# One-hot column copied during the first transposition of a recurrent step; stores of gate inputs and result cut by rows

### Which function is being tuned?

```python
def step(carry, xt):                       # 625 steps, one node each
    h, c = carry
    gates = xt @ Wx + h @ Wh + b           # i, f, o, g: 4 x 512
    c = sigmoid(f) * c + sigmoid(i) * tanh(g)
    h = sigmoid(o) * tanh(c)
    return (h, c), h
...
return x                                   # result, 625 x 512 float32
```

### Which lines change?

- ACT copies the one-hot column of step t+1 at the start of step t's gate work, as soon as `ls_full[0]` says that the first sum of step t is complete; before, it did so after the tanh of cell half 0.
- Each store of a `gate_inputs` tile is two transfers, of 112 and of 13 rows. The waits count accordingly.
- The result is stored tile by tile as each tile is complete, again as 112 and 13 rows; before, in one transfer at the end.
- The four blanking memsets of the recurrence's sums are issued on DVE among the last four gate-input pieces rather than after them.

```diff
+ROW_SPLIT = ((0, 112), (112, R))
...
                         sp.wait_ge(*made("L1f.gxlow", 4 * t + 4))
-                        sp.dma_start(gx_d[t * R:(t + 1) * R, :, :], gx_parts[t % 2][0:R, :, :]).then_inc(gx_out[t % 2], 16)
+                        for a, b in ROW_SPLIT:
+                            sp.dma_start(gx_d[t * R + a:t * R + b, :, :], gx_parts[t % 2][a:b, :, :]
+                                         ).then_inc(gx_out[t % 2], 16)
...
-            sp.wait_ge(*half_done(last))
-            sp.dma_start(io["out"].rearrange("(t p) f -> p t f", p=R), X[0:R, :, :]).then_inc(out_done, 16)
-            sp.wait_ge(out_done, 16)
+            for t in range(NT):
+                sp.wait_ge(*evacd("L3f.y7", t))
+                for a, b in ROW_SPLIT:
+                    sp.dma_start(io["out"][t * R + a:t * R + b, :], X[a:b, t, :]).then_inc(out_done, 16)
+            sp.wait_ge(out_done, 32 * NT)
...
                     if t >= 2 and j == 0:
-                        act.wait_ge(gx_out[t % 2], 16 * (t // 2))
+                        act.wait_ge(gx_out[t % 2], 32 * (t // 2))
...
                 def pick_step(t):
+                    act.wait_ge(ls_full[0], t)
                     nc.scalar.activation(picked[:, :], pick[:, bass.ds(t, 1)], ACT.Copy).then_inc(ls_picked, 1)
 
                 def step(t, last=False):
+                    if not last:
+                        pick_step(t + 1)
                     gates(0, t)
                     cell(0, t)
-                    if not last:
-                        pick_step(t + 1)
                     gates(1, t)
                     cell(1, t)
                     keep(t)
                 act.wait_ge(*made("sort.consts"))
-                pick_step(0)
+                nc.scalar.activation(picked[:, :], pick[:, 0:1], ACT.Copy).then_inc(ls_picked, 1)
...
                     if i >= 2:
                         gx_low(i - 2)
+                    home = (first["L1f.gx"][0] + i) % SLOTS
+                    if i >= 4 * NT - SLOTS and home % 2 == 0:
+                        dve.wait_ge(*evacd("L1f.gx", i))
+                        for f in range(2):
+                            V.memset(ls_sum[home // 2][f], 0.0).then_inc(ls_blank, 1)
...
-                for u in range(2):
-                    for f in range(2):
-                        V.memset(ls_sum[u][f], 0.0).then_inc(ls_blank, 1)
```

More of the change, by code:

```diff
@@ L537, in gate_inputs @@
                         sp.wait_ge(*made("L1f.gxlow", 4 * t + 4))
-                        sp.dma_start(gx_d[t * R:(t + 1) * R, :, :], gx_parts[t % 2][0:R, :, :]).then_inc(gx_out[t % 2], 16)
+                        for a, b in ROW_SPLIT:
+                            sp.dma_start(gx_d[t * R + a:t * R + b, :, :], gx_parts[t % 2][a:b, :, :]
+                                         ).then_inc(gx_out[t % 2], 16)
                         if t == 0:
-                            sp.wait_ge(gx_out[0], 16)
+                            sp.wait_ge(gx_out[0], 32)
                             for g in range(3):
                                 gx_load(sp, g, gx_first)
-                    sp.wait_ge(gx_out[0], 48)
-                    sp.wait_ge(gx_out[1], 32)
+                    sp.wait_ge(gx_out[0], 96)
+                    sp.wait_ge(gx_out[1], 64)
                     for g in range(3, GX_HOMES):
@@ L668, in _ @@
                 pool.wait_ge(pad_out, 32)
-                pool.wait_ge(gx_out[0], 48)
-                pool.wait_ge(gx_out[1], 32)
+                pool.wait_ge(gx_out[0], 96)
+                pool.wait_ge(gx_out[1], 64)
                 pool.wait_ge(ls_turned[1], GX_FROM[2] + 2)
```

### What did one profiled run look like?

How to read it: one execution, slowest core, us unless ns; L and a number is a source line. 1 busy time by engine, 2 the same in 40 slices (tenths; PEclk the granted TensorE clock), 3 DMA queues, 4 the chain that set the end, 5 groups by cost and what they waited for, 6 DMA issues and landing times.

```text
span 4733.9 us, 136928 instructions
## 1 busy us (share of the span) xinstructions
PE 4430.5 (94%) x53052; PEld 2175.6 (46%) x53052; DVE 2338.7 (49%) x10628; ACT 1799.4 (38%) x7133; POOL 361.7 (8%) x351
## 2 busy tenths in 40 slices
PE   9878898899999999999999999899989998799998
PEld 7445554344444333444444333333346745555554
DVE  6324314566666666666666666566632524611111
ACT  0010111566666444666666444444431511111111
POOL 0000001000000222000000221012210001000000
PEclk9998899999999999999999999999998989789999
DMA  2000102520000000000000000000003312011111
GB/s 70 27 31 28 43 27 84 168 89 0 9 0 0 2 2 4 1 0 0 0 0 1 2 2 5 0 1 1 1 25 79 73 37 74 30 45 63 62 55 37
DMA packets 49386, 139.42 MB, mean 29 GB/s; under 512 B 25236, under 2 KB 33195, under 8 KB 37911
## 3 DMA queue, kind: packets, MB, share of 16 engines
q1 hardware_dynamic: 39065, 113.72, 7.2%
q0 software_dynamic: 10208, 24.08, 2.6%
HBM read 114.92 MB, written 22.60 MB: 29 GB/s over the span
## 4 chain that ended last, share of the span: by engine, by line
PE 83%; DVE 8%; ACT 5%; issue 3%; DMA 1%; POOL 0%; DVEq 0%; ACTq 0%; POOLq 0%
PE PS L1001 38%; PE PS L719 31%; PE PS L995 5%; PE PS L1057 3%; DVE ls_turn L1971 3%; PE PS L805 2%; ACT ls_th L1399 2%; ACT ls_gate L1392 1%; DVE ls_pr L1979 1%; DMA gate_inputs<-BUF 1%; PE PS L750 1%; PE PS L1135 1%; ACT picked L1408 1%; PE PS L1185 1%; PE PS L1125 1%
## 5 line engine op out<-in xcount | busy, mean ns | idle before, releaser
L1001 PE MATMUL PS<-BUF,ls_hid 128*1 128x256 f32 x40000 | 2272.1, 379 | 0.0
L1001 PEld LDWEIGHTS PS<-BUF,ls_hid 128*1 128x1 f32 x40000 | 930.4, 84 | 1096.1 <-DVE ls_hid L1998 141.5
L1971 DVE STREAM_TRANSPOSE ls_turn<-PS 128x192 f32<-128x192 f32 x1250 | 474.2, 379 | 515.1 <-PE PS L1001 515.1
L1399 ACT ACTIVATE ls_th<-ls_pr 128x1 f32<-128x1 f32 x2500 | 600.4, 287 | 144.8 <-DVE ls_pr L1979 35.0
L719 PE MATMUL PS<-ring,BUF 128*125 128x512 f32 (+1 forms) x1440 | 619.2, 589 | 23.1 <-DVE BUF L1722 5.8
L719 PE MATMUL PS<-BUF,ring 128*128 128x512 f32 (+1 forms) x2176 | 599.2, 437 | 2.3 <-ACT BUF L1280 1.4
L1392 ACT ACTIVATE ls_gate<-ls_turn 128x6 f32<-128x6 f32 x1250 | 265.4, 212 | 826.8 <-DVE ls_turn L1971 826.8
L1998 DVE SCALAR_TENSOR_TENSOR ls_hid<-ls_gate,ls_th 128x1 f32<-128x1 f32 x2500 | 371.5, 160 | 250.3 <-ACT ls_th L1399 214.8
L719 PEld LDWEIGHTS PS<-BUF,ring 128*128 128x128 f32 x2176 | 332.4, 192 | 275.8 <-issue 273.7
L719 PEld LDWEIGHTS PS<-ring,BUF 128*125 128x125 f32 x1440 | 270.6, 190 | 352.8 <-issue 333.1
L1288 ACT ACTIVATE BUF<-PS,cols 128x625 f32<-128x625 f32 x130 | 101.5, 782 | 625.4 <-PE PS L719 622.5
(11 more groups left out here) (311 smaller groups left out, 3073.8 us busy)
## 6 DMA issues: line engine op xcount, KB each, us to landing
cell_bias<-BUF SPq DMA_DIRECT2D x5, 2441.4 KB
BUF<-cell_bias POOLq DMA_DIRECT2D x5, 2441.4 KB, 14.8
ring<-in_L_wo SPq DMA_DIRECT2D x11, 1024.0 KB, 4.8
ring<-in_L_wi SPq DMA_DIRECT2D x8, 1024.0 KB, 4.9
ring<-in_L_wg SPq DMA_DIRECT2D x8, 1024.0 KB, 4.8
ring<-in_L_wout SPq DMA_DIRECT2D x8, 1024.0 KB, 4.8
gate_inputs<-BUF SPq DMA_DIRECT2D x5, 1500.0 KB
BUF<-in_L_wh SPq DMA_DIRECT2D x4, 1024.0 KB, 12.8
```

Source lines behind the costliest of these rows:

```text
L1001: ins = nc.tensor.matmul(ls_sum[u][f][32 * q:32 * q + 1, :].rearrange("p (j n) -> p j n", j=4), ls_hid[:, c:c + 1], ls_half[:, q, c, :, f, :],
L1399: nc.scalar.activation(ls_th[:, f, c:c + 1], ls_pr[:, f, c:c + 1], ACT.Tanh, scale=0.5, bias=ls_pr[:, f, 2 + c:3 + c]).then_inc(ls_tanh[f], 1)
L1971: V.transpose(ls_turn[:, f, 2:8, :], ls_sum[u][f][:, 64:256].rearrange("p (g n) -> p g n", g=6)).then_inc(ls_turned[f], 1)
```

### How fast was the old version?

| | us |
|---|---|
| time, median of 3 (4726.86 to 4728.31) | 4727.78 |
| the profiled execution: its own time / its span | 4735.63 / 4733.9 |
| L1001 matmuls of the recurrence, x40000: busy | 2272.1 |
| L995 seeding, weight loads, x5000: idle before, released by ACT `picked` L1408 | 318.6 |
| L995 seeding, matmuls: idle before, released by ACT `picked` L1408 | 94.8 |
| L1971 transposition on DVE, x1250: idle before, released by PE | 515.1 |
| result store: bytes / mean rate while it runs | 1.28 MB / about 127 GB/s |

### What happened to the run time?

The kernel now needs 0.82% less time.

| | before | after |
|---|---|---|
| time, median of 4, us | 4727.32 (4726.35 to 4728.31) | 4688.82 (4685.73 to 4689.78) |
| ratio after / before, 95% interval | | 0.9918 [0.9906, 0.993] |
| span of the profiled execution, us | 4733.9 | 4684.0 |
| first copy of a finished hidden state (ACT L1404, then L1410) starts at, us | 882.8 | 869.2 |
| from the first of these 625 copies to the last, us | 2606.4 | 2591.2 |

What follows compares the result with a forecast made beforehand. The prediction took the recurrent step's ring, the gate-input stores and the final store as what counts. Its terms, 32 + 3 + 21 + 3 + 9 = 68 us, gave 4660 us, likely range 4636 to 4690 us.

Steps and rivals of the forecast that it cites:

- rank-pass steps: Recurrent steps with rank matmuls: 0.12 us read as PE backlog, removed by earlier seeding; 320 steps, up to 38 us, counted 32.
- the tail at the end: Final result store: with only the last tile left to store, 12 us becomes about 3 us, a gain of 9 us.
- upper end: Slow end of the likely range, 4690 us, where the recurrent steps gain nothing.
- the plain steps: The 305 other recurrent steps: hidden half 1 already ends the wait, so 0.01 us each, 3 us.
- The gate-input stores and the blanking: Before the recurrence: 112-row stores free buffers, 21 of 44.6 us return; earlier blanking lets PE start sooner, 3 us.
- The danger named: ACT's copy ahead of half 0's gates delays them 0.2 us per step, 125 us, giving 4820 us; chance of slower 0.03.

### Why the prediction's sum was too large, and its range still held

In a step of the recurrence TensorE (PE) seeds two sums, then adds to them in 64 matmul instructions; DVE and ACT make the hidden state from them, half 0 first, half 1 after it, and 16 of PE's instructions for the next first sum have to wait for half 1. From one first sum to the next this is a ring. In 320 of the 625 steps, the rank-pass steps, PE also has two matmuls of a sort to do; the other 305 are called plain.

The forecast was 4660 us, in a range of 4636 to 4690 us, with 0.95 for faster; the measured time is 4688.8 us, faster by 38.5 us instead of the 68 us forecast. The direction and the tail at the end were right, three terms were not, and the time fell just inside the upper end. That it did is luck. The upper end stood for steps that gain nothing, which by the forecast's own terms (21 + 3 + 9 = 33 us) is 4727.8 - 33 = 4695 us and not 4690 us. Of those 33 us only 22.9 us came, and what brought the time back inside was the plain steps, counted at 3 us and worth 15 us: at 3 us the kernel would have taken about 4701 us.

**What made the kernel faster.** Three separate effects, of 15, 13 to 15 and 8 us, seen in the traces of both kernels and tested by taking parts away. The early copy of the one-hot column: with it alone the kernel took 4708.9 us against 4726.3 us, and the steps of the recurrence 15.3 us less, all of it in plain steps. The cut of the stores into 112 and 13 rows: with the stores left whole, and all else of the change in place, the kernel took 4703.2 us, 14.4 us more, of which 13.2 us lay at the start of the recurrence. The result stored tile by tile: even with whole rows the tail behind the last issue is 4.4 us instead of 12.0 us, with the cut 2.7 us.

**The rank-pass steps (forecast 32 us, measured 0).** This is the step that failed. I took the 1.28 us between hidden half 1 and the next transposition on DVE, against 1.16 us in plain steps, for backlog of PE that an earlier seeding would take away: "With the column copied early, the seeding follows the rank matmuls at once". The backlog was real, but its cause was not the late column. PE works without a pause in these steps, and the seeding already followed the rank matmuls as closely as it can: 3.46 us of additions, 0.41 us of rank matmuls and 0.32 us of seeding are the 4.19 us period, in the chain of the kernel before as in that of the changed one. A wait that is put down to the column, 0.22 us ahead of the seeding's weight load in the kernel before, reads 0.22 us "issue" in the changed kernel: the same time under another name. So the limit of these steps is the work of PE itself. Two runs show it from both sides: with 0.43 us less matmul work in each rank-pass step the period fell from 4.19 to about 4.02 us and the kernel took 4638.2 us; with 0.22 us more in every step, only these 320 steps grew, and the kernel took 4760.2 us (each is one execution).

**The plain steps (forecast 3 us, measured 15 us).** I held that hidden half 1 already ends the wait in these 305 steps. What it ended was the wait of the weight loads, which stood 0.29 us for it but run ahead of the matmuls; the array itself still had work left when hidden half 1 came, about 0.05 us by the gain, an estimate. With the column early the loads stand 0.59 us, the distance to the transposition went from 1.16 to 1.11 us, and the period from 4.12 to 4.07 us. The chain of work that ended last shows it: before, a step passed through the column's copy, the seeding and 40 additions, now only through DVE, ACT and the 16 instructions that follow hidden half 1. The column's late copy was part of the ring and is now beside it, so more PE time saved ahead of half 1 would give nothing: 8 additional matmuls did not lengthen a plain step. The Trainium skill, "TensorE: Matmul & The Clock Gate", section "The mechanism" of its part on packing, describes a window in which PE pulls weight loads ahead of running matmuls; the trace agrees: in a plain step of the kernel before the first 24 loads take 1.06 us, while 24 of 64 matmul instructions take 24/64 of 3.46 us, about 1.30 us.

```profile
1802.09 1.06 PEld L1001 LDWEIGHTS PS<-BUF,ls_hid 128*1 128x1 f32 x24
```

**The gate-input stores and the blanking (forecast 21 + 3 us, measured 13.6 us).** The mechanism was right: the stores became faster (13.0 to 6.6 us for the first), and ACT's waits for a buffer that a store still held fell from 28.9 to 6.2 us. The size was wrong because I set the new limit by the work of DVE and ACT alone and overlooked PE: its 160 matmuls for the gate inputs need 68.8 us from 789.6 us on, whatever the stores do, and they ended at 858.95 us before and 858.45 us after. Of the 44.6 us of store waits in the chain, 38.3 us lay ahead of 858.95 us, beside this work. Only the backlog behind it could come back: 16.35 us from the last of these matmuls to the seeding, which became 3.34 us. The blanking's share is 2.9 us (with it put back, the first hidden state is copied at 872.1 instead of 869.2 us), close to the 3 us forecast; with slow stores about 1.2 us of it are left.

**The tail (forecast 9 us, measured 9.3 us).** Right: 12.0 us became 2.7 us, against about 3 us expected.

**The danger named, 0.2 us in each step from the copy ahead of the gates,** didn't come. The copy starts 0.08 to 0.09 us after the transposition does and ends before it; the gates start 0.42 us after the transposition's start in both kernels.

### What carries over to other kernels?

Before you price a wait by the time that stands in its row, add up the busy time of the engine behind it over one period: where additions, rank matmuls and seeding already fill 4.19 of 4.19 us, an operand that comes earlier gives nothing. A transfer in the chain that ended last returns at most what the second chain beside it leaves, here the matmuls that ended at 858.95 us before and 858.45 us after. And look at the row count of a store: 125 rows went out at 122 GB/s, 112 + 13 rows at 229 GB/s; other cuts were not tried.

### What did the runs show of the hardware?

- A group of 8 seeding matmuls takes 0.32 us in the chain when it follows the rank matmuls, but 0.22 us when it follows 8 others of its kind (0.32 us of L1014, then 0.22 us of L1001 in the kernel with twice the seeding). So 0.1 us depend on what stands ahead and not on the group's own work; what makes them up was not tested.
- A wait between weight loads is not a pause of the array: the loads stood 0.29 us in the plain steps of the kernel before, and moving the seeding up still gained 0.05 us.
- The shorter pause did not give the first step its clock. Before, with a pause of 15.14 us, the granted clock was 0.50 from 866 to 874 us, the lower of the two levels, and 0.64 from 876 to 880 us; in the changed kernel, with pauses of 0.79 and 1.80 us, it was 0.57 from 862 to 866 us (0.64 and 0.57 are mixtures of both levels). The first step's additions took 4.98 and 5.14 us, against 3.46 us in the steps behind it.
- The same program, run behind the recurrence, took 1232.7 us in one profiled execution and 1220.9 us in another, at mean granted clocks of 0.92 and 0.95 in its first 510.8 us. Such a difference is about as large as each of the three effects studied here, so they were read from the stretches where they lie, not from the spans.
